# A transposed, strided PSUM copy split between ScalarE and GpSimd in a token-mixing, LSTM and experts kernel

## The edit

ScalarE copies bank 7 into one of three plain buffers `normed_rows`. GpSimd, behind its weight splitting, copies each plain buffer into the batch's strided column of `xs`. ScalarE waits for the sort of three batches before, ahead of writing to its buffer again.

```diff
+        normed_rows = [sb(f"normed_rows{k}", [P, T], F16) for k in range(3)]
+        s_nx = sem("normed_sorted")
...
                 pool.wait_ge(m.s_raw, m.n_raw)
                 split_weights(nc.gpsimd, Links(pool, s_split), m, bias_part, bias_left)
+                steps = m.xs[:, COLS:COLS + T * B].rearrange("p (t b) -> p t b", b=B)
+                for b in range(B):
+                    pool.wait_ge(s_nk, b + 1)
+                    nc.gpsimd.tensor_copy(steps[:, :, b], normed_rows[b % 3][:]).then_inc(s_nx, 1)
...
                     if t == 13:
                         act.wait_ge(s_nT, b + 1)
-                        S.copy(m.xs[:, COLS:COLS + T * B].rearrange("p (t b) -> p t b", b=B)[:, :, b],
-                               m.bank[7][:].bitcast(F16)).then_inc(s_nk, 1)
+                        if b >= 3:
+                            act.wait_ge(s_nx, b - 2)
+                        S.copy(normed_rows[b % 3][:], m.bank[7][:].bitcast(F16)).then_inc(s_nk, 1)
```

## What the kernel has to compute

```
x: (16, 1, 1024, 64)                        # B = 16 batches, T = 1024 tokens, D = 64
h = tok(x)                                  # per batch: q, k, v; (d_gamma * (q k^T)) v; @ Wo + bo; prelu
h = h + attn(layernorm(h))                  # LSTM encoder forward and backward over 1024 steps, LSTM decoder, @ Wo + bo
h = h + ffn(layernorm(h))                   # top 2 of 8 experts: gelu(x W1 + b1) W2 + b2
```

## Where the time went without the edit

| what | value |
|---|---|
| time, median of 3 | 4055.97 us (4055.7 to 4057.27) |
| the profiled execution's own time / its span | 4059.22 us / 4057.4 us |
| busy share of the span: PE, DVE, ACT, POOL | 92%, 79%, 45%, 2% |
| token mixing: first and last copy into `xs` start at | 84.1 us and 487.9 us |
| copy into `xs` (L582), 16 times | median 4495 ns |
| 200 to 250 us: PE, DVE, ACT, POOL busy | 42.22, 34.12, 18.58, 0.00 us |
| 200 to 250 us: granted TensorE clock | 0.86 |

### One profiled run, no edit

How to read it: one execution, slowest core, us unless ns; L and a number is a source line. 1 busy time by engine, 2 the same in 40 slices (tenths; PEclk the granted TensorE clock), 3 DMA queues, 4 the chain that set the end, 5 groups by cost and what they waited for, 6 DMA issues and landing times. The chain is left out here.

```text
span 4057.4 us, 159902 instructions
## 1 busy us (share of the span) xinstructions
PE 3735.3 (92%) x59839; PEld 2527.7 (62%) x59839; DVE 3216.8 (79%) x23274; ACT 1822.8 (45%) x9834; POOL 86.1 (2%) x131
## 2 busy tenths in 40 slices
PE   6888799999999999999999799999998999899898
PEld 3222377777777777777777655655555555555564
DVE  5766699999999999999999766767666677666775
ACT  3333355555555555555555343434444343434443
POOL 6100000000000000000000000000000000000000
PEclk8888899999999999999999799999999999999999
DMA  3000000000000000000000000000000000000000
GB/s 88 16 21 16 14 3 3 3 3 3 3 3 3 3 4 3 3 4 3 3 3 4 5 6 6 8 7 7 6 7 6 7 7 7 7 6 6 7 7 7
DMA packets 49586, 33.99 MB, mean 8 GB/s; under 512 B 37661, under 2 KB 46877, under 8 KB 48806
## 3 DMA queue, kind: packets, MB, share of 16 engines
q1 hardware_dynamic: 48806, 23.77, 2.3%
HBM read 15.37 MB, written 8.39 MB: 6 GB/s over the span
## 5 line engine op out<-in xcount | busy, mean ns | idle before, releaser
L733 PE MATMUL bank<-xs,ident 128*128 128x128 f16 x13490 | 1202.4, 222 | 0.0
L733 PEld LDWEIGHTS bank<-xs,ident 128*128 128x128 f16 x13490 | 824.4, 98 | 60.5 <-issue 38.2
L742 PEld LDWEIGHTS bank<-enc_hi,u_lo 128*128 128x128 f16 x8192 | 350.3, 98 | 321.1 <-DVE enc_hi L788 311.5
L745 PE MATMUL bank<-enc_lo,u_hi 128*128 128x16 f16 x8192 | 529.9, 173 | 10.7 <-DVE enc_lo L794 8.9
L742 PE MATMUL bank<-enc_hi,u_lo 128*128 128x16 f16 x8192 | 532.9, 173 | 5.8 <-DVE enc_hi L788 4.5
L767 DVE SCALAR_TENSOR_TENSOR terms_dec<-ifg_cell_dec 128x32 f32<-128x32 f32 x1024 | 197.4, 193 | 417.6 <-ACT ifg_cell_dec L753 407.0
L753 ACT ACTIVATE ifg_cell_dec<-bank 128x48 f32<-128x48 f32 x1024 | 216.1, 211 | 659.4 <-PE bank L745 659.4
L742 PE MATMUL bank<-enc_hi,u_hi 128*128 128x16 f16 x8192 | 502.3, 170 | 0.0
L742 PEld LDWEIGHTS bank<-ring_hi,u_lo 128*128 128x128 f16 x4096 | 175.8, 97 | 484.7 <-DVE ring_hi L788 465.5
L742 PE MATMUL bank<-ring_hi,u_lo 128*128 128x16 f16 x4096 | 264.3, 173 | 183.7 <-DVE ring_hi L788 149.8
L745 PEld LDWEIGHTS bank<-enc_lo,u_hi 128*128 128x128 f16 x8192 | 341.6, 97 | 87.7 <-DVE enc_lo L794 16.8
(11 more groups left out here) (269 smaller groups left out, 7960.9 us busy)
## 6 DMA issues: line engine op xcount, KB each, us to landing
g_rows<-tok_d_gamma_batched_dram SPq DMA_DIRECT2D x8, 512.0 KB, 6.7
x_rows<-in_x_dram SPq DMA_DIRECT2D x16, 256.0 KB, 3.1
kept_h<-tok_ln_h SPq DMA_DIRECT2D x32, 128.0 KB, 2.0
res<-kept_h SPq DMA_DIRECT2D x32, 128.0 KB
out_dram<-sums SPq DMA_DIRECT2D x32, 128.0 KB
raw_wd<-in_L_attn_Wd_dram SPq DMA_DIRECT2D x2, 256.0 KB
raw_experts<-in_L_ffn_W_dram SPq DMA_DIRECT2D x2, 256.0 KB
raw_u<-in_L_attn_Uf_dram SPq DMA_DIRECT2D x1, 256.0 KB
```

The source lines that it names most:

```text
L733: nc.tensor.matmul(spare, m.ident16[:], m.xs[:, COLS:COLS + P], start=False, stop=True, skip_group_check=True)
L742: nc.tensor.matmul(z[k], w[:, g, :], h_hi, start=False, stop=False, skip_group_check=True)
L745: last = nc.tensor.matmul(z[k], m.u_hi[c.d][:, g, :], h_lo, start=False, stop=True, skip_group_check=True)
```

## Forecast, written ahead of the run

Token mixing's batch length was taken as set by the wait behind ScalarE's strided copy. From 4056 us, less 63 for 14 batches and 2 for the fifteenth, plus 1 for the last sort: 3992 us, 3972 to 4012 8 times in 10.

## Timing with the edit

The kernel now needs 1.7% less time.

| | before | after |
|---|---|---|
| time, median of 4 | 4056.62 us (4055.7 to 4058.47) | 3994.93 us (3982.73 to 3998.0) |
| ratio after/before, 95% interval | | 0.9831 (0.9817 to 0.9845) |
| span of the profiled execution | 4057.4 us | 3995.9 us |
| token mixing ends (first encoder matmul starts) | 492.63 us | 426.20 us |
| from there to the decoder's first gate activation | 1769.5 us | 1762.9 us |

The kernel is faster by 61.7 us. In the profiled pair token mixing alone is 66.4 us shorter; the two later stages, whose code is the same, differ by -6.6 and +11.5 us.

The account below looks back on a forecast made before the run.

Parts of the forecast that it names:

- The main cause: Token mixing: ScalarE's 4.49 us strided copy delays the key tile's activation; VectorE stands still 3.52 us, TensorE 3.89 us.
- 14 batches: Token mixing: about 4.5 us saved in each of 14 batches, 63 us in all.
- the copy of the fifteenth batch: Last batch of token mixing: no key tile stands behind its copy; given 2 us of saving.
- the last sort at the end: End of token mixing: 1.0 + 4.6 us on the path in place of 4.5, so 1 us given back.
- The plain copy takes 1.01 us: ScalarE's copy from PSUM into plain rows: 1012 ns in place of 4.49 us, freeing ScalarE 3.5 us earlier.
- TensorE's products after the gap and the second wait: Token mixing: next four products fall from 1.98 to about 1.1 us; VectorE's 2.74 us wait before x_split loses about 0.9.
- 4.5 us for every batch: Token mixing: 4.3 us from VectorE's two waits, with a little more behind it about 4.5 us a batch.
- The sort takes 4.6 us: GpSimd's strided copy: 1.04 us plain cast times ScalarE's stride factor, 4.49 over 1.01, gives about 4.6 us.
- The sort is free but for the last: GpSimd, idle after its weights, sorts off the path; the sort lies on it only once, behind the last batch.
- the way to a slower kernel that the prediction named: GpSimd's sort holds up VectorE: a 16 us sort would cost 8 us a batch, about 4120 us; slower given 0.05.

## Review

### Why the prediction was right, and where its steps were off

**The main cause.** The strided copy stood in ScalarE's queue ahead of the key tile's eviction, and VectorE and TensorE stood still behind it. The prediction said so, and three runs show it. With the copy plain, VectorE's wait of 3.52 us a batch for the key tile is gone and a batch takes 22.33 us in place of 27.3. With the old 4.5 us copy left as it was and only moved behind the eviction, the wait went too, and the kernel took 4020.52 us against 4064.13; part of the gain is missing there, since `yT` and `x_split` then stand behind the copy (VectorE waits 3.10 us for `x_split`, in the changed kernel 1.85). And with the copy left in its place and TensorE's gap filled with matmuls whose results nothing reads, the wait stayed at 3.56 us and the kernel took 4043.21 us against 4064.13: that is the share of the clock alone, 1.5 of the 5.0 us a batch.

**The sum.** The prediction was 3992 us, the time is 3994.93. By the profiled spans, from one `yT` (the eviction that ends a batch's products) to the next:

| term | predicted | measured in the profile |
|---|---|---|
| 14 batches | 63 us (4.5 each) | 62.6 us: the first two 3.9 together, the other twelve 58.7 (4.9 each) |
| the copy of the fifteenth batch | 2 us | 3.3 us |
| the last sort at the end | -1 us | -0.9 us |
| start, up to the first `yT` | nothing | 1.5 us |
| encoder, then decoder | nothing | 6.6 us, then -11.5 us |

- *The plain copy takes 1.01 us, by a copy of the same shape elsewhere.* Right to the hundredth.
- *TensorE's products after the gap and the second wait shrink by 0.9 us each.* Right: 1.98 to 1.08 us, and 2.74 to 1.85 us. The prediction read this from the rows and did not name the cause, the granted clock of 0.50 (1.2 GHz) behind the gap.
- *4.5 us for every batch.* The term mis-sized: 4.97 us once the stage runs evenly, since the wait for the query tile falls as well, from 1.4 to 0.8 us; the prediction left it out. That too is the clock's part: with the gap filled and the copy as before, it fell to the same 0.8 us. For the first two batches the term is only 2.0 us each. GpSimd still splits the weights there, until about the same time in both kernels, and holds VectorE: the last 128x512 operation held takes 3.96 us before and 3.95 after, and ends at 115.41 and 114.35 us, so a lead of 4.3 us at the second `yT` (87.70 against 91.99 us) has shrunk to 1.1 us. That the two errors cancel in the sum is chance.
- *The sort takes 4.6 us, by ScalarE's factor for the stride.* It takes 4.60 us. It was a guess by analogy, and the traces hold nothing that would make it a rule.
- *The sort is free but for the last.* Right, but with far less room than the prediction gave it. It estimated 8 us from a sort's start to the first VectorE operation that GpSimd could hold, with the small 128x8 operations in mind. The first of these, the mean, starts 9.3 us after the sort's start (219.34 against 210.04 us). But `x_split`, with both inputs in SBUF, comes only 4.3 us after it, at 214.38 us, 0.26 us before the sort ends, and still takes 0.69 us. With each sort done three times `x_split` once met a sort and took 3.37 us, and an operation of the layer norm with both inputs in SBUF took 4.11 us in place of 0.68 in most batches; both ended within 0.05 us of the sort. The kernel then took 4072.3 us against 4064.13 for the kernel before, all of the gain lost. So the way to a slower kernel that the prediction named is real, and nearer than it said: in the changed kernel `x_split` ends 0.43 us after the sort, so by an estimate from these rows a sort some 0.4 us longer would have begun to hold it. The Trainium skill, page "SBUF — State Buffer", section "SBUF: two separate sides", calls the port pair of VectorE and GpSimd an exclusive lock that an operation with two SBUF inputs takes against a GpSimd operation that reads SBUF; the 4.11 us that end with the sort, and the 0.69 us of the gated tile beside it, agree.

**What the nearness hides.** The later stages have the same code, and yet the decoder took 1795.3 us in the profile before and 1806.8 us after. In the profiles of the old copy moved, of the filled gap and of three sorts it took 1802.7, 1803.6 and 1793.5 us, so it scatters by 13 us without regard to the change. The decoder's blocks of 32 steps mostly take 54 to 55 us and now and then 3 us more. What sets these off was not tried. The four runs of the changed kernel, 3982.73 to 3998.0 us, follow the mean granted clock (0.972 and 0.962 of full speed). That the median came within 3 us of the forecast is therefore partly chance; the stage's 66.4 us against the predicted 64 is the better comparison.

### What to carry to other kernels

Look for the engine that stands behind a wait, then at what its releaser had ahead in its own queue: here ScalarE was busy 45% of the span, and one 4.5 us instruction in the wrong place made VectorE wait 3.5 us in each of 14 batches. Add the clock to the price of a gap: the work after a gap of 3.9 us on TensorE ran at a granted clock of 0.50 and cost 1.5 us a batch more. Work handed to GpSimd was free here only because it ended just as VectorE's next operation with two inputs in SBUF began. Measure that distance first, and look at every operation on the way: the prediction thought of the small ones, and `x_split` came 5 us earlier.

### What the runs showed of the hardware

- A copy of 128x1024 f16 values from PSUM takes ScalarE 1.01 us into plain rows and 4.49 us into elements 32 bytes apart; GpSimd's copy from plain rows in SBUF into the same places takes 4.60 us. The Trainium skill, page "SBUF — State Buffer", section "Door 1: The DMA port swizzle", speaks of 16-byte lines in SBUF and a penalty for each access that crosses to a new one; here every write does, and the 4.49 against 1.01 us fits that; no run here varied the step.
- 16 matmuls of constants (15 of them in the trace, 3.62 us a batch) kept TensorE's granted clock at 1.00 from 150 to 400 us and made the kernel 0.5% faster, though VectorE's wait stayed.
- GpSimd holds VectorE by the kind of operation. During a sort the gated tile, one input in PSUM, took 0.69 us, and a sum of the layer norm (`TENSOR_REDUCE`, its one input in SBUF) 0.67 us, as without a sort; two operations with both inputs in SBUF took 4.11 and 3.37 us in place of 0.7.
